# The last step of a layer norm: from an activation on ScalarE to a tensor_scalar on VectorE

**Profile.** The page is one execution under the profiler, slowest core; times in us unless marked ns, Lnnn a source line. Parts: engine busy times, 40 slices in busy tenths (PEclk is TensorE's granted clock), DMA queues, the critical chain, the costliest instruction groups (busy, mean ns, idle before and its releaser), DMA issues.

```text
span 861.2 us, 14211 instructions
## 1 busy us (share of the span) xinstructions
PE 824.7 (96%) x4988; PEld 721.2 (84%) x4988; DVE 580.3 (67%) x1302; ACT 641.6 (74%) x1163; POOL 243.2 (28%) x329
## 2 busy tenths in 40 slices
PE   3989999999999999999999999999999999899986
PEld 3878888888888898888888888888888787688775
DVE  6567576775677666775767756776677747746764
ACT  6878776887768876788768877688777864865773
POOL 1033222331242322423133312433222403322222
PEclk9999999999999999999999999999999999999998
DMA  7200000001010011001010010100100000000001
GB/s 222 75 21 1 2 1 1 2 1 50 1 49 1 1 51 39 12 1 41 10 50 1 2 49 1 50 1 2 50 25 1 1 1 25 1 25 25 1 25 49
DMA packets 21158, 20.77 MB, mean 24 GB/s; under 512 B 2768, under 2 KB 20576, under 8 KB 21088
## 3 DMA queue, kind: packets, MB, share of 16 engines
q1 hardware_dynamic: 20560, 19.36, 7.2%
q10 hardware_dynamic: 528, 0.52, 0.2%
HBM read 11.49 MB, written 8.39 MB: 23 GB/s over the span
## 4 chain that ended last, share of the span: by engine, by line
PE 71%; DVE 12%; ACT 8%; issue 5%; DMA 2%; POOL 2%; SPq 0%; DVEq 0%; POOLq 0%; ACTq 0%
PE bank L980 20%; PE bank L965 20%; PE bank L1025 7%; PE bank L1000 5%; PE bank L969 5%; PE bank L943 4%; PE bank L955 3%; PE bank L1009 3%; DVE bn L815 3%; ACT r L679 2%; DVE r2l L846 2%; DVE sq L840 2%; PE bank L1035 1%; ACT xn L660 1%; DVE proj_in L898 1%
## 5 line engine op out<-in xcount | busy, mean ns | idle before, releaser
L846 DVE TENSOR_TENSOR r2l<-sq,r2h 128x512 fp32r<-128x512 f32 x256 | 186.5, 730 | 127.4 <-ACT sq L689 113.3
L980 PE MATMUL bank<-projT,r2h 128*128 128x256 f32 x1024 | 254.5, 283 | 6.6 <-DVE ffn L857 5.0
L980 PE MATMUL bank<-projT,r2l 128*128 128x256 f32 x1024 | 249.8, 279 | 0.0
L679 ACT ACTIVATE r<-bank,fc_scale 128x512 f32<-128x512 f32 x256 | 174.6, 682 | 92.5 <-PE bank L969 88.9
L980 PEld LDWEIGHTS bank<-projT,r2h 128*128 128x128 f32 x1024 | 192.9, 188 | 17.5 <-DVE r2l L846 9.9
L965 PE MATMUL bank<-xh,fcT 128*128 128x512 f32 x512 | 204.9, 400 | 0.7 <-ACT r L679 0.5
L965 PE MATMUL bank<-xl,fcT 128*128 128x512 f32 x512 | 200.6, 392 | 0.0
L980 PEld LDWEIGHTS bank<-projT,r2l 128*128 128x128 f32 x1024 | 192.8, 188 | 7.1
L684 ACT ACTIVATE r2h<-r 128x512 fp32r<-128x512 f32 x256 | 161.9, 633 | 23.5 <-PE bank L980 0.4
L618 POOL TENSOR_TENSOR X<-X,proj_in 128x256 f32<-128x256 f32 x64 | 50.7, 792 | 248.6 <-ACT proj_in L715 248.6
L840 DVE TENSOR_TENSOR sq<-r 128x512 f32<-128x512 f32 x128 | 90.4, 706 | 34.2 <-ACT r L679 33.5
(11 more groups left out here) (116 smaller groups left out, 1168.5 us busy)
## 6 DMA issues: line engine op xcount, KB each, us to landing
X<-in_L_attn_x_dram SPq DMA_DIRECT2D x16, 512.0 KB, 5.0
out_dram<-X SPq DMA_DIRECT2D x16, 512.0 KB, 3.2
proj_in<-in_L_ffn_w_proj_dram SPq DMA_DIRECT2D x1, 1024.0 KB, 8.1
fc_in<-in_L_ffn_w_fc_dram ACTq DMA_DIRECT2D x1, 512.0 KB, 5.5
fc_in<-in_L_ffn_w_fc_dram SPq DMA_DIRECT2D x1, 512.0 KB, 4.8
X<-in_L_attn_Wc_dram SPq DMA_DIRECT2D x1, 512.0 KB, 3.8
W_in<-in_L_attn_W_dram SPq DMA_DIRECT2D x1, 256.0 KB, 6.9
bcb<-in_L_attn_bc_dram SPq DMA_DIRECT2D x1, 128.0 KB, 5.9
```

What stands on the lines that cost most here:

```text
L679: nc.scalar.activation(r[t % 2][:, :], work[s.bank][:, :], ACT.Relu, scale=fc_scale[:, s.j:s.j + 1]).then_inc(relu_done, 1)
L846: nc.vector.tensor_tensor(r2l[t % 4][:, :], sq[t % 2][:, :], r2h[t % 4][:, :].bitcast(F32), ALU.subtract)\
L980: last = nc.tensor.matmul(acc[c // 2][:, (c % 2) * D:(c % 2 + 1) * D], half[t % 4][:, c * P:(c + 1) * P], projT[:, s.j, :], start=(s.j == ...
```

**Old kernel.**

- median of 3 runs: 862.88 us (862.55 to 864.18)
- the profiled execution's own time: 863.19 us
- its span in the profile: 861.2 us, granted clock 0.995
- TensorE matmul (PE) busy: 824.7 us, 96%
- TensorE weight load (PEld) busy: 721.2 us, 84%
- ScalarE (ACT) busy: 641.6 us, 74%
- VectorE (DVE) busy: 580.3 us, 67%
- GpSimd (POOL) busy: 243.2 us, 28%
- chain that ended last: PE 71%, DVE 12%, ACT 8%, issue 5%

**Task.**

```python
def _layernorm(x, axis=-1, eps=1e-05):
    m = jnp.mean(x, axis=axis, keepdims=True)
    v = jnp.var(x, axis=axis, keepdims=True)
    return (x - m) / jnp.sqrt(v + eps)
...
    def _L0_ffn_ref(x, fast_b, w_fc, w_proj, u, v, gate):
...
        h = _bitlinear(x, w_fc) + gate * (x @ v.T @ fast_b.T @ u.T)
        r = jnp.maximum(h, 0.0)
        return _bitlinear(r * r, w_proj)
    x = L0_attn_x
    x = x + 0.5 * _L0_ffn_ref(_layernorm(x, axis=-1), ...)
    x = x + _L0_attn_ref(_layernorm(x, axis=-1), ...)
    x = x + 0.5 * _L0_ffn_ref(_layernorm(x, axis=-1), ...)
```

**Modification.** The step "norm" leaves the program of ScalarE and enters that of VectorE, at the same place in the list of steps. The four activations (Identity with scale rstd and bias shift, one for each block of 128 tokens) become four tensor_scalar operations (multiply by rstd, add shift). The waits and the semaphore are the same, on the other engine.

```diff
--- before.py
+++ after.py
@@ -651,16 +651,6 @@
                         act.wait_ge(blocks_done, n + 1)
                         nc.scalar.activation(blocks(n)[1], bank[BLOCK_BANK[n]][:, :], ACT.Copy)\
                             .then_inc(blocks_copied, 1)
-                    elif s.name == "norm":
-                        q, src = s.prep, tokens(s)
-                        wait(act, shift_done, q + 1)
-                        if q >= 2:
-                            wait(act, turned, 2 * (q - 1))
-                        for c in range(GC):
-                            last = nc.scalar.activation(xn[q % 2][:, c, :], src[:, c, :], ACT.Identity,
-                                                        scale=rstd[q % 2][:, c:c + 1],
-                                                        bias=shift[q % 2][:, c:c + 1])
-                        last.then_inc(xn_ready, 1)
                     elif s.name == "turn":
                         for k in range(KT):
                             wait(act, turned, 2 * s.prep + k + 1)
@@ -820,6 +810,15 @@
                         for c in range(GC):
                             last = nc.vector.bn_aggr(moments[q % 2][:, c, :], bn[:, c, :])
                         last.then_inc(moments_done, 1)
+                    elif s.name == "norm":
+                        q, src = s.prep, tokens(s)
+                        wait(dve, shift_done, q + 1)
+                        if q >= 2:
+                            wait(dve, turned, 2 * (q - 1))
+                        for c in range(GC):
+                            last = nc.vector.tensor_scalar(xn[q % 2][:, c, :], src[:, c, :], rstd[q % 2][:, c:c + 1],
+                                                           shift[q % 2][:, c:c + 1], ALU.mult, ALU.add)
+                        last.then_inc(xn_ready, 1)
                     elif s.name == "turn":
                         for k in range(KT):
                             high, low = halves(s, k)
```

**Estimate beforehand.** The prediction took TensorE to bound the kernel and summed +1.5 us at the head, -1.5 and +1.0 at the end to +1.0 us on 862.9: 863.9 us, range 859.5 to 868.0.

**After the run.** Slower: a run takes 3.8% more time than it did.

The changed kernel takes 896.38 us (median of 4, 895.04 to 896.48) against 863.53 us (median of 4, 862.55 to 864.55): a ratio of 1.0377, 95% interval 1.0359 to 1.0395, 33 us slower. That is outside the forecast range of 859.5 to 868.0 us. The profiled execution took 895.04 us, with a span of 892.6 us.

What follows compares the result with a forecast made beforehand.

Steps and rivals of the forecast that it cites:

- Only the head and the stretch from 600 us on can move: Whole run: TensorE, busy 199.85 of 200.00 us from 400 to 600 us, leaves nothing to gain there; VectorE has room.
- The size of a norm: All 48 norms on VectorE: an estimated 1.5 us each, 72 us in all, raising its busy time to about 652 us.
- The head: Start of the kernel: first norm waits behind proj_in's masks, first transposes of xn 2.1 us later; net +1.5 us.
- earlier block copies: Start of the kernel: ScalarE's block copies come 2 us earlier and give about 0.6 us back.
- The end: From about 600 us on: 1.5 us taken back, 1.0 us added to the waits for r2l.
- an earlier relu and a shorter norm: From about 600 us on: both together take back 1.5 us.
- The strongest way to the other side: Last third: earlier relu, r2h and sq halve waits for xn and r2l (5.3 us); 859.1 us; faster by over 0.2%: 0.27.

**Why the prediction was wrong.**

In this part xn is the result of a norm; ffn, zt and yl are other results that VectorE makes and TensorE waits for: the output of a feed-forward part as it is read out, a small product, and the low part of the tokens that are summed up. sq is a square that VectorE makes for the down matmuls, the second half of a feed-forward part. minus_peak is an operation that VectorE makes once a batch.

**The main cause.** The norm on VectorE costs 33 us because it holds an in-order engine, for 1.38 us undisturbed and up to 3.30 us beside additions of GpSimd, ahead of what TensorE needs next. With the norms cut to one block of four, at the same places and behind the same waits, the kernel took 867.5 us in place of 896.4. With the norm left on ScalarE and only made a second time on VectorE it took 888.0 us: 24.8 us come with xn still made by ScalarE.

**"Only the head and the stretch from 600 us on can move."** This is the step that failed: the middle, put at nothing. TensorE busy for 199.85 of 200 us said rightly that ScalarE's relief could gain nothing there. It was taken to say too that nothing could be lost, because VectorE was busy for only 139 of 200 us. But a busy share is an average, and the slack that counts is that of each operation until TensorE asks for its result. VectorE after the change was busy for only 154 of 200 us, 77%, and TensorE waited for it three times a batch: 0.83 us for yl, 1.22 for zt, 1.25 for xn. A batch went from 100.43 to 104.00 us, and the five intervals of the middle cost 17 of the 31 us of span, where zero had been forecast. With TensorE saturated, a delay beyond that slack showed in the time; it was not hidden.

**The size of a norm.** 1.5 us had been estimated from a scalar_tensor_tensor of the same shape; undisturbed it is 1.38 us. VectorE's busy time however rose by 84.0 us, 1.75 us for each of the 48 norms, against the 72 us of the forecast. The norms themselves took 87.9 us: 34 of them about 1.38 us, and 14, each beside additions of GpSimd, 2.80 to 3.30 us. This contention the forecast did not have at all:

```profile
420.92 2.92 DVE L819 TENSOR_SCALAR xn<-X,rstd,shift 128x256 f32<-128x256 f32 x4
...
420.48 2.56 POOL L612 TENSOR_TENSOR X<-X,ffn 128x512 f32<-128x512 f32 x2 [8.68 <-DVE ffn L856]
...
420.92 0.99 DVE L819 TENSOR_SCALAR xn<-X,rstd,shift 128x256 f32<-128x256 f32 x1
...
421.83 1.37 DVE L819 TENSOR_SCALAR xn<-X,rstd,shift 128x256 f32<-128x256 f32 x1
...
421.71 1.34 POOL L612 TENSOR_TENSOR X<-X,ffn 128x512 f32<-128x512 f32 x1
```

The first line is VectorE's timeline, the second GpSimd's: a norm of twice the length beside two additions. The others are single operations of the same stretch: the first two of the norm's four are the long ones, and the other two took 0.40 us each. With GpSimd's additions cut to one or two columns no operation of a norm took over 418 ns (1386 before), the norms took 66.0 us in place of 87.9, and the kernels before and after differed by 20.4 us (856.4 and 876.8) in place of 33. The Trainium skill, "SBUF — State Buffer", section "Who interferes with whom", says that VectorE and GpSimd share one pair of SBUF ports, that a tensor_scalar in a two-port mode takes it for the whole instruction, and that the later of the two waits until the other has finished. The trace agrees: the two long operations end 0.15 us behind the end of the first and of the second addition (421.91 against 421.76, 423.20 against 423.05), and all 26 lengthened operations among the 192 end 0.15 to 0.16 us behind the end of an addition. That the tensor_scalar ran in a two-port mode no run here shows. The same section has a VectorE instruction with two SBUF inputs contend with a GpSimd one that reads SBUF; the trace has such an sq at 480.63, 1.77 us in place of 0.69 us while the additions ran to 481.85.

**The head, forecast at 1.5 us.** The first norm did end about 2 us later, behind the masks of proj_in, as forecast (TensorE began to transpose xn at 21.11 against 19.15 us). But the first minus_peak is 7.45 us late. Two terms were missing. VectorE waited for the shift of a later norm, then made that norm, and only then the ffn that TensorE was waiting for:

```profile
54.31 1.38 DVE L819 TENSOR_SCALAR xn<-X,rstd,shift 128x256 f32<-128x256 f32 x4 [1.83 <-POOL shift L605]
55.73 1.29 DVE L856 TENSOR_TENSOR ffn<-bank,proj_row 128x512 f32<-128x512 f32 x2
...
56.56 0.55 PE L979 MATMUL bank<-projT,r2h 128*128 128x256 f32 x1 [4.70 <-DVE ffn L856]
```

Up to this gap TensorE ran 1.8 us behind (a matmul at 51.47 against 49.69 us), so of the 0.6 us that earlier block copies were to give back little came. The gap was 1.49 us before; 1.83 + 1.38 = 3.21 us were added. ScalarE had stood and waited for the same shift for 2.55 us before the change, and TensorE had no gap there that ScalarE ended. Then TensorE came out of 4.70 us of idle time at half its clock (after the width of the stretch: busy time of PE, PEld, DVE, ACT and POOL, then the granted clock):

```profile
56.50:60.00 3.50, 3.44 (x12) 3.18 (x13) 3.40 (x4) 0.00 (x0) 2.97 (x2) 0.50 0.02 5
```

0.50 is the 1.2 GHz level. The down matmuls started every 0.21 us up to 61.6 us and every 0.12 us behind it, and the 21 matmuls behind the gap took 5.50 us up to the next transposes (56.56 to 62.06) in place of 3.18 (51.58 to 54.76), 2.3 us more. 1.8 + 3.2 + 2.3 = 7.3 us, nearly all of the 7.45 us.

**The end, forecast at -0.5 us net.** It lost 6.8 us, and 6.0 of them are gaps of TensorE, which add up to 18.6 us there in place of 12.6. The gains set down for an earlier relu and a shorter norm didn't come. TensorE waited for VectorE's xn up to 2.51 us at a time, where its longest gap for ScalarE's xn in that part had been 1.14 us; for the low part of the transposed xn 2.57 us in place of 0.39; and for a relu of ScalarE 2.02 us in place of 0.86:

```profile
704.75 0.47 PE L999 MATMUL bank<-xnTh,W1h 128*128 128x512 f32 x1 [2.02 <-ACT r L669]
...
764.75 1.82 PE L942 MATMUL bank<-ident,xn 128*128 128x128 f32 x8 [2.51 <-DVE xn L819]
...
780.43 0.47 PE L999 MATMUL bank<-xnTh,W1h 128*128 128x512 f32 x1 [2.57 <-DVE xnTl L826]
```

Waits for xn itself grew only from 2.9 to 4.0 us. The extra ones are spread over several results; which norm lies behind each was not followed up.

**The strongest way to the other side** had been a gain from ScalarE running ahead. ScalarE did: it waited for TensorE 145.6 us in front of the relu in place of 88.9. That went into ScalarE's own idle time: TensorE had no gap to close in the middle, and at the end its gaps grew. The Trainium skill, "Perfetto Trace Analysis", section "Optimizing Scalar/DVE Operations", says that an operation is faster on VectorE where it has a performance mode there, and that giving work to ScalarE may pay once VectorE is saturated. VectorE was the faster here too (1.38 against 2.07 us), though no run shows in which mode. The move still lost, with VectorE at 67% before it and 74% after, far from saturated.

**Places, not load.** With the 16 norms of phase B back on ScalarE and 32 left on VectorE the kernel took 876.7 us, 19.7 of the 33 us less for a third of the norms. With all 48 on VectorE and only two per middle batch moved in its order it took 887.2 us, 9.2 us less for no change in work. What stays open is how much of the 13 us that went with GpSimd's long additions is contention itself rather than GpSimd reaching shift earlier, and which places at the end of the run cost its 6.8 us.

**What to carry to other kernels.**

Before work is moved onto an in-order engine, read for each place what that engine makes next and how long ahead of its consumer that is; a busy share of 70% says nothing of it, and where the consumer is saturated, as TensorE was here, a delay beyond that slack shows in the time. Look too at what the new operation waits for (here shift), since everything behind it waits as well, and at what GpSimd does at that moment, since four tensor_scalar of 1.38 us together took 2.8 to 3.3 us beside GpSimd's additions. Where the move is made all the same, its place in the engine's order is the first thing to tune: two moved norms gave 9.2 us.

**What the runs showed of the hardware.**

- Four tensor_scalar of 128x256 float32 from SBUF to SBUF, with two per-partition scalars, took 1.38 us in a row (409 ns each in the median, with overlap); four activations of the same size took 2.07 us (587 ns each).
- Beside additions of GpSimd between SBUF tiles, the same four took up to 3.30 us (one alone up to 1.39), each lengthened one ending about 0.15 us behind the end of an addition; and a tensor_tensor of 128x512 with both inputs in SBUF took 1.77 us in place of 0.69.
- Even the kernel before gains from shorter additions of GpSimd: 856.4 against 863.2 us. VectorE's busy time fell by 12.7 us there (580.3 to 567.6) and by 35.2 us in the changed kernel (664.3 to 629.1).
